# Value products two steps behind the scores, one unit of maxima per group on other engines, and stores by chunk

## The diff under test

- In all three softmax attentions the values of a step are multiplied two steps later, after the first scores of that step. The order of scores and units within a step is new: the first unit's two heads stand between scores 1, 2 and 3, the second unit follows the last scores.
- In the two full attentions one unit of 32 in each group but the first (15 per attention) is a side unit. TensorE scores it one head at a time into the banks of the scores, ScalarE copies it to SBUF, and GpSimd takes its maxima by halving, nine levels of subtract, maximum with zero and add.
- In the linear attention the denominators get their 1e-6 from ScalarE, the partial sums have two buffers, and the quotients of a chunk come one tile later on VectorE.
- The result is stored by four DMAs, each after its chunk's sum, within the last block, instead of by one DMA in a block of its own.

```diff
     for i, (b, g) in enumerate(groups):
+        if i and not causal:
+            sides.append((max(0, start[i - 1] - GAP), (i, CT - 1, 0, PARTS - 1)))
...
+                    if (i, tt, pair, part) in [side for st, side in sides]:
+                        continue
                     shapes.append((i, tt, pair, part, width, causal and UNIT * part + width == seen))
...
+        for k, (at_step, side) in enumerate(sides):
+            if st in (at_step, at_step + 1):
+                e["jobs"].append(("side", (k, st - at_step)))
...
+        def pe_side(pe, job):
+            k, h = job
...
+            pe.matmul(bank(bank_of[n]), q, keys_of, start=True, stop=True).then_inc(s["filled"], 1)
+        def act_side(act, job):
...
+            act.copy(SIDE[k % 2][:, h, :], bank(bank_of[n])).then_inc(s["drained"], 1)
+        def pool_side(pool, k):
...
+            for level in range(LEVELS):
+                n = UNIT >> (level + 1)
+                if level:
+                    pool.wait_ge(s["tree"], 3 * (LEVELS * k + level))
+                pool.tensor_tensor(now[:, :, 0:n], now[:, :, 0:n], now[:, :, n:2 * n], ALU.subtract).then_inc(s["tree"], 1)
+                pool.wait_ge(s["tree"], 3 * (LEVELS * k + level) + 1)
+                pool.tensor_scalar(now[:, :, 0:n], now[:, :, 0:n], 0.0, None, ALU.max).then_inc(s["tree"], 1)
+                pool.wait_ge(s["tree"], 3 * (LEVELS * k + level) + 2)
+                dst = now[:, :, 0:n] if n > 1 else mx_[:, i % 2, tt, 2 * pair:2 * pair + 2, part:part + 1]
+                pool.tensor_tensor(dst, now[:, :, 0:n], now[:, :, n:2 * n], ALU.add).then_inc(s["tree"], 1)
...
         def dve_maxima(dve, i, u_end):
             dve.wait_ge(s["max"], u_end)
+            if sides and i:
+                dve.wait_ge(s["tree"], 3 * LEVELS * sum(1 for st, side in sides if side[0] <= i))
...
                         pe_scores(pe, st, 0)
-                        if first is not None:
-                            pe_unit(pe, first, (1,))
+                        if st >= 2:
+                            pe_values(pe, st - 2)
                         pe_scores(pe, st, 1)
                         if first is not None:
                             pe_unit(pe, first, (0,))
                         pe_scores(pe, st, 2)
-                        if second is not None:
-                            pe_unit(pe, second, (1,))
+                        if first is not None:
+                            pe_unit(pe, first, (1,))
                         pe_scores(pe, st, 3)
                         if second is not None:
-                            pe_unit(pe, second, (0,))
-                        if st:
-                            pe_values(pe, st - 1)
+                            pe_unit(pe, second)
                     elif st == n_steps:
+                        pe_values(pe, st - 2)
                         pe_values(pe, st - 1)
...
+                if tag == "second":
+                    for c in range(CHUNKS):
+                        sp.wait_ge(s["acc"], 2 * CHUNKS + c + 1)
+                        sp.dma_start(out[0, CHUNK * c:CHUNK * c + CHUNK, :].rearrange("(t p) d -> p t d", p=P),
+                                     X[:, CHUNK * c:CHUNK * c + CHUNK].rearrange("p (t d) -> p t d", d=D)).then_inc(s_out, 16)
+                    sp.wait_ge(s_out, 16 * CHUNKS)
...
                 def quotients(c):
-                    dve.tensor_scalar(DEN, red[:, :, DH], 1e-6, None, ALU.add).then_inc(s["den"], 1)
-                    dve.wait_ge(s["den"], done + 1)
-                    dve.reciprocal(RDEN, DEN).then_inc(s["den"], 1)
+                    dve.wait_ge(s["eps"], c + 1)
+                    dve.reciprocal(RDEN, DEN).then_inc(s["rden"], 1)
```

More of the change, by code:

```diff
@@ L56, in attention_schedule @@
     steps = [(i, kt) for i, (b, g) in enumerate(groups) for kt in range(keys[b])]
-    units, made = [], [0.0]
+    units, made, sides = [], [0.0], []
     for i, (b, g) in enumerate(groups):
+        if i and not causal:
+            sides.append((max(0, start[i - 1] - GAP), (i, CT - 1, 0, PARTS - 1)))
         shapes = []
@@ L102, in attention_schedule @@
         hand[tail + 1 + k] = op or ("", 0)
-    return keys, groups, start, steps, units, early, sched, hand, tail
+    return keys, groups, start, steps, units, sides, early, sched, hand, tail
 def build(nc, x, a_wq, a_wk, a_wv, a_wo, l_wqkv, l_bqkv, l_wo, l_bo, ln1_g, ln1_b, f_wqkv, f_bqkv,
@@ L406, in attention @@
         s = phase_sems("attention", (*(f"spread{n}" for n in range(3)), "st", "mv", "ve", "rstd", "xh", "turned", "xt", "qk", "a0", "r1", "a1", "a2k", "a2q", "vp", "vt", "u",
-                                     "filled", "drained", "score", "max", "part", "minus", "rows", "pv", "kept", "rcp", "done", "masked", "bv", "bvo", "bo", "uve", "ur",
+                                     "filled", "drained", "score", "max", "part", "minus", "rows", "pv", "kept", "rcp", "done", "masked", "bv", "bvo", "bo", "tree",
                                      *(f"g_{n}" for n in HAND), *(f"h_{n}" for n in HAND)))
-        keys, groups, start, steps, units, early, sched, hand, tail = attention_schedule(causal)
+        keys, groups, start, steps, units, sides, early, sched, hand, tail = attention_schedule(causal)
         n_steps, n_groups = len(steps), len(groups)
@@ L660, in pool_residual @@
         def pool_residual(pool):
-            pool.tensor_scalar(VE[:, :], var, 1e-5, None, ALU.add).then_inc(s["uve"], 1)
-            pool.wait_ge(s["uve"], 1)
+            pool.tensor_scalar(VE[:, :], var, 1e-5, None, ALU.add).then_inc(s["u"], 1)
+            pool.wait_ge(s["u"], 1)
             if ready:
@@ L667, in pool_residual @@
                 pool.wait_ge(s["xh"], TILES)
-            pool.tensor_tensor(RSTD[:, :], VE[:, :], MHALF[:, :], ALU.pow).then_inc(s["ur"], 1)
-            pool.wait_ge(s["ur"], 1)
+            pool.tensor_tensor(RSTD[:, :], VE[:, :], MHALF[:, :], ALU.pow).then_inc(s["u"], 1)
+            pool.wait_ge(s["u"], 2)
             for i in range(TILES):
@@ L672, in pool_residual @@
                                    ALU.subtract, ALU.mult).then_inc(s["u"], 1)
-            pool.wait_ge(s["u"], TILES)
+            pool.wait_ge(s["u"], TILES + 2)
             u = U[:, :].rearrange("p (t d) -> p t d", d=D)
@@ L686, in attention, with pe_spread_done @@
         spread_seen, drained_seen = set(), [0]
-        def pe_unit(pe, u, heads=(1, 0)):
+        def pe_spread_done(pe, j, keys_chunk, queries_chunk):
+            for w, c in ((0, keys_chunk), (1, queries_chunk)):
+                if ("spread", (w, j, c)) in place:
+                    if place["spread", (w, j, c)] >= drained_seen[0]:
+                        drained_seen[0] = place["spread", (w, j, c)] + 1
+                        pe.wait_ge(s["drained"], drained_seen[0])
+                elif batch_of(w, j, c) not in spread_seen:
+                    spread_seen.add(batch_of(w, j, c))
+                    pe.wait_ge(s[f"spread{batch_of(w, j, c)}"], n_batch[batch_of(w, j, c)])
@@ new lines, in attention @@
+        SIDE = [arena(16384 + 2 * UNIT * i, 2 * UNIT).rearrange("p (h k) -> p h k", h=2) for i in range(2)]
+        LEVELS = UNIT.bit_length() - 1
+        def pe_side(pe, job):
+            k, h = job
+            i, tt, pair, part = sides[k][1]
+            b, g = groups[i]
+            n = place["side", job]
+            bank_free(pe, n)
+            pe_spread_done(pe, 2 * g + pair, part, b)
+            q = qt_[half(h, MROW), 2 * g + pair, CHUNK * b + P * tt:CHUNK * b + P * tt + P]
+            keys_of = kt_[half(h, MROW), 2 * g + pair, UNIT * part:UNIT * part + UNIT]
+            pe.matmul(bank(bank_of[n]), q, keys_of, start=True, stop=True).then_inc(s["filled"], 1)
@@ new lines, in act_side @@
+        def act_side(act, job):
+            k, h = job
+            n = place["side", job]
+            act.wait_ge(s["filled"], n + 1)
+            if k >= 2 and h == 0:
+                act.wait_ge(s["tree"], 3 * LEVELS * (k - 1))
+            act.copy(SIDE[k % 2][:, h, :], bank(bank_of[n])).then_inc(s["drained"], 1)
+        def pool_side(pool, k):
+            i, tt, pair, part = sides[k][1]
+            now = SIDE[k % 2]
+            pool.wait_ge(s["drained"], place["side", (k, 1)] + 1)
+            for level in range(LEVELS):
[8 more added lines that the diff above has]
+                pool.tensor_tensor(dst, now[:, :, 0:n], now[:, :, n:2 * n], ALU.add).then_inc(s["tree"], 1)
@@ L689, in pe_unit @@
+        def pe_unit(pe, u, heads=(0, 1)):
             i, tt, pair, part, width, diagonal = units[u]
             b, g = groups[i]
-            if heads[0] == 1:
+            if heads[0] == 0:
                 if u >= 2:
                     pe.wait_ge(s["max"], u - 1)
[L694 to L702, removed]
+                pe_spread_done(pe, 2 * g + pair, part, b)
@@ L714, in pe_unit @@
                                         start=False, stop=m == 1)
-            if heads[-1] == 0:
```

(62 more changed lines are left out.)

## What the kernel has to compute

```python
x = x + causal_attention(layernorm(x))          # softmax(q k^T * scale, causal) v, out @ Wo.T
x = x + ffn(layernorm(x))                       # below
x = x + linear_attention(layernorm(x))          # running sums of elu(k)+1 times v
x = x + ffn(layernorm(x))

def ffn(x):
    xn = ln(x)                                  # full attention, no mask
    scores = einsum('bqhd,bkhd->bhqk', q, k) / sqrt(dh)
    x = x + softmax(scores) @ v @ Wo + bo
    ...                                         # one of 8 experts per token, and a residual MLP
    return x + ff

# linear attention, per head
output = context / (norm[..., None] + 1e-6)
```

## Baseline

| | |
|---|---|
| time, median of 3 runs | 2262.11 us (2260.2 to 2266.39) |
| the profiled execution | 2258.21 us, its span 2256.5 us, mean granted TensorE clock 0.95 |
| busy, share of the span | TensorE 2009.4 us (89%), VectorE 1813.2 (80%), ScalarE 1621.8 (72%), GpSimd 323.1 (14%) |
| causal attention | about 60 to 520 us of the span |
| first full attention | about 520 to 1130 us |
| linear attention | about 1300 to 1400 us |
| second full attention | about 1440 to 2120 us |

### One profiled run, no edit

How to read it: one execution, slowest core, us unless ns; L and a number is a source line. 1 busy time by engine, 2 the same in 40 slices (tenths; PEclk the granted TensorE clock), 3 DMA queues, 4 the chain that set the end, 5 groups by cost and what they waited for, 6 DMA issues and landing times. The chain is left out here.

```text
span 2256.5 us, 37131 instructions
## 1 busy us (share of the span) xinstructions
PE 2009.4 (89%) x13792; PEld 678.6 (30%) x13801; DVE 1813.2 (80%) x2234; ACT 1621.8 (72%) x3297; POOL 323.1 (14%) x590
## 2 busy tenths in 40 slices
PE   6878999977999999999987966789999999999876
PEld 3322222331222222222236743312222222222375
DVE  7778899639999999999923478799999999997333
ACT  5667888763888888888873421458888888888533
POOL 2211101132000000000013256500000000000122
PEclk9989999997999999999998979879999999999888
DMA  4310000003000000000011100230000000001011
GB/s 104 74 25 2 2 1 2 1 10 61 11 1 1 1 1 1 1 1 1 1 43 51 39 5 1 29 52 2 1 1 1 1 1 1 1 1 39 6 59 54
DMA packets 42232, 39.04 MB, mean 17 GB/s; under 512 B 6086, under 2 KB 34851, under 8 KB 42067
## 3 DMA queue, kind: packets, MB, share of 16 engines
q1 hardware_dynamic: 40018, 32.63, 7.1%
q0 software_dynamic: 2048, 4.20, 0.6%
HBM read 14.52 MB, written 7.86 MB: 10 GB/s over the span
## 5 line engine op out<-in xcount | busy, mean ns | idle before, releaser
L782 DVE TENSOR_REDUCE MX<-PS 128x2 f32<-128x1024 f32 (+2 forms) x1344 | 1526.7, 1181 | 107.7 <-PE PS L710 71.2
L840 ACT ACTIVATE AR<-PS 128x512 f32<-128x512 f32 (+2 forms) x2688 | 1349.6, 589 | 210.1 <-PE PS L730 208.3
L710 PE MATMUL PS<-KT,QT 48*128 48x512 bf16 (+3 forms) x2688 | 844.5, 386 | 65.1 <-DVE MX L782 53.8
L730 PE MATMUL PS<-QT,KT 51*128 51x512 bf16 (+2 forms) x2688 | 800.7, 378 | 44.5 <-ACT AR L840 11.7
L743 PE MATMUL PS<-AR,V 128*9 128x512 f32 (+3 forms) x5376 | 688.7, 584 | 3.2 <-ACT AR L840 2.2
L730 PEld LDWEIGHTS PS<-QT,KT 51*128 51x128 bf16 x2688 | 202.8, 94 | 779.4 <-ACT AR L840 646.5
L710 PEld LDWEIGHTS PS<-KT,QT 48*128 48x128 bf16 x2688 | 187.9, 94 | 310.3 <-DVE MX L782 288.9
L743 PEld LDWEIGHTS PS<-AR,V 128*9 128x9 f32 x5376 | 80.1, 88 | 161.3 <-issue 136.2
L801 POOL CAST MP<-NM 128x16 bf16<-128x16 f32 x48 | 9.5, 199 | 744.3 <-DVE NM L789 744.3
L828 POOL TENSOR_TENSOR XH<-AR,RC 128x128 f32<-128x128 f32 x48 | 19.5, 407 | 605.6 <-PE PS L730 480.5
L1350 ACT ACTIVATE AR<-PS,AR 128x128 f32<-128x128 f32 x192 | 54.4, 372 | 41.9 <-PE PS L1402 41.9
(11 more groups left out here) (217 smaller groups left out, 1342.1 us busy)
## 6 DMA issues: line engine op xcount, KB each, us to landing
KT<-AR SPq DMA_DIRECT2D x36, 128.0 KB
QT<-AR SPq DMA_DIRECT2D x48, 96.0 KB
QT<-in_L_ffn_W_dram SPq DMA_DIRECT2D x2, 2048.0 KB, 8.3
AR<-slot_in_dram SPq DMA_DIRECT2D x12, 256.0 KB, 4.3
slot_out_dram<-AR SPq DMA_DIRECT2D x48, 64.0 KB, 1.5
W2S<-in_L_ffn_W_dram SPq DMA_DIRECT2D x8, 256.0 KB, 4.9
slot_in_dram<-AR SPq DMA_DIRECT2D x1, 1536.0 KB, 7.3
QT<-AR SPq DMA_DIRECT2D x96, 6.0 KB
```

What stands on the lines that cost most here:

```text
L710: ins = pe.matmul(dst, q, k, start=True, stop=not diagonal)
L730: pe.matmul(dst[:, lo:CHUNK], k, q, start=True, stop=True).then_inc(s["filled"], 1)
L782: dve.tensor_reduce(mx_[:, i % 2, tt, 2 * pair:2 * pair + 2, part], src, AX.X, ALU.max).then_inc(s["max"], 1)
L840: act.activation(dst, bank(bank_of[n])[:, lo:CHUNK], ACT.Exp, scale=SCALE).then_inc(s["drained"], 1)
```

## Expected

The prediction took VectorE's score reductions to bound the full attentions and summed 2262 - 24 (full attentions) - 3 (causal) - 2 (linear) - 3 (store) = 2230 us, 8 in 10 between 2206 and 2258.

## Measured

Slower: a run takes 1.5% more time than it did.

The changed kernel takes 2296.89 us (median of 3 runs, 2296.85 to 2299.84) against 2262.11 before: 1.015 times as long, 95% interval 1.0127 to 1.0174, where 2230 us was forecast. The profiled span grew by 38.6 us, from 2256.5 to 2295.1, though VectorE works 33 us less (1779.8 after, 1813.2 before).

The account below looks back on a forecast made before the run.

Parts of the forecast that it names:

- In the full attentions VectorE sets the pace.: Full attentions: VectorE reduces scores for 481.2 of 500 us, so one of 32 reductions fewer saves at most 35 us.
- the gain of 24 us: Full attentions: two thirds of the at most 35 us from taking 30 reductions off VectorE's path.
- The copies fit only if the 0.31 us waits can be filled; scores ahead of values, with a lag of two, do that.: Full attentions: ScalarE needs 35.9 us a group with two 0.59 us copies, VectorE 37; reordering fills ScalarE's waits.
- The copy of a group's finished sums waits for a later value product, about 0.5 us.: End of a group: the reordering delays this copy, costing about 0.5 us of ScalarE time by estimate.
- The way to a slower time that the prediction gave, 2284 us: TensorE limits 160 causal steps and side copies starve VectorE about 1 us a group: 2262 + 32 + 30 - 35 - 5; slower 0.11.
- The small terms: Outside the full attentions: 3 us off the causal attention, 2 off the linear attention, 3 off the final store.
- The store by chunks: End of the kernel: storing by chunk leaves only a quarter for last, saving 3 us.
- the 3 us: Causal attention: no reduction goes, but smoother feeding may give 3 us.
- The linear attention's 2 us: Linear attention: its four quotients lose an add and a wait each, saving some 2 us.

## Review

### Why the prediction was wrong

The forecast was 2230 us, faster than the 2262.11 us of before; measured were 2296.89 us, slower by 34.8 us.

**Main cause.** A plain step of the attentions isn't paced by VectorE but by a loop through TensorE, ScalarE and the three PSUM banks of the scores: values 0.98 us, the next score on its way to ScalarE 0.42, its exponential and the restart of the score that waits for its bank 0.65, the start of the next values 0.32, together 2.37 us. With half of the reductions left out of the kernel before, the step stayed at 2.37 us and the group of 16 steps went from 39.29 to 39.24 us. With half of them left out and a fourth bank for the scores, the step fell to 1.96 us and the time from 2239 to 2055 us (one run each). The change takes 30 reductions away, which the loop doesn't feel, and puts two ScalarE copies with their scores into it in each of these groups. A full group went from 39.29 to 40.72 us. With the unit simply dropped and no copies it was 39.75 us (2271.93 us in all), so 0.97 of the 1.43 us are the two copies, and 0.46 are the reordering, which lengthens the steps with other jobs at a group's end. The two full attentions grew by about 39 us together, the span of the profiled execution by 38.6.

**"In the full attentions VectorE sets the pace."** This step failed, and it carried the gain of 24 us. VectorE was busy for 481 of 500 us, but its two reductions (2 x 1.18 us) and the loop happened to take the same 2.37 us a step, and a share of busy time doesn't tell which of the two sets it. The Trainium skill, Perfetto Trace Analysis, section "Identifying the Most-Contended Engine", says that the engine with the highest occupancy is the one to optimise first. Here VectorE was that engine in the stretch read, it lost one reduction in 32, and the plain step did not change; the measurement decides. The Trainium skill, Perfetto Trace Analysis, section "Optimization Strategy", fits better: "Consistent bubbles" on the engine that should be saturated can mean that there isn't enough SBUF or PSUM for the next tile. ScalarE's 0.31 us in every step was such a bubble, and with half of the reductions left out a fourth bank removed it (0.0 us before 591 exponentials). With all 32 units VectorE would probably be the next limit once the loop is open, since 31 or 32 reductions at 1.18 us each need 36.6 or 37.8 us of a group; that wasn't tried.

**"The copies fit only if the 0.31 us waits can be filled; scores ahead of values, with a lag of two, do that."** The condition was right, and the claim failed. One score moved ahead of the values, but four still stand between two value products and still share three banks, so the chain is the same one with other numbers: the wait is 0.30 us after as before, the step 2.37 us. A wait inside a closed loop is no room: with the side units but the old order in a step, the side steps were 2.86 and 3.32 us in place of 2.38 and 2.72, 1.08 us a group, and the kernel took 2287.25 us; with the side jobs each in a step of its own, these steps were 2.86 us too.

**"The copy of a group's finished sums waits for a later value product, about 0.5 us."** Right in kind and size: in a plain full group it waits 0.51 us, where before it waited in only 3 of 48 groups, and the steps around the context cost 1.33 us over plain ones, not 0.96. In the causal attention, where only the reordering acts, groups of 16 steps went from 38.77 to 39.15 us.

**What the prediction did not see in the reordering.** The row job, which transposes the next group's maxima, used to stand behind a step's value products; now it stands ahead of them, right behind the last unit, before VectorE and GpSimd have the maxima ready. With the side units removed and the new order kept, TensorE waits 0.98 us there, the row step is 3.71 us, the group 40.60 and the time 2303.76 us. In the changed kernel the dropped unit makes the maxima earlier and hides this wait. So neither half of the change is a gain alone: the reordering costs 1.31 us a group, the side units 1.08, both together 1.43.

**The way to a slower time that the prediction gave, 2284 us.** The direction came true by another cause. It named TensorE, losing a paired start of 0.2 us in each of 160 causal steps, as the new limit; the causal attention took 408.2 us from first to last value product, against 410.1. Its other half, that the side copies are not absorbed and cost about 1 us a group, is what happened; but its sum still took off 35 us for VectorE's reductions, which didn't come, and added 32 us for TensorE, which didn't come either. That it lies within 13 us of the measured time is luck.

**The small terms.** The store by chunks gave what was forecast: from the last sum to the end 2.7 us, not 5.9. In the causal attention 1.9 of the 3 us came, 408.2 for 410.1 us. The linear attention's 2 us came and were lost again, by one trace each: from its first product on VectorE to its last quotient it took 54.4 us, not 59.3 (what share of that is the adds and waits isn't shown). But ScalarE's first copy for the output projection now stands behind its last denominators, TensorE waits 4.03 us for it, and from the last quotient to the last output sum 11.7 us pass instead of 4.9, at a granted clock of 0.58 instead of 1.00. Together that is 66.1 us after and 64.1 before.

### What to carry to other kernels

Before work is moved off the busiest engine, follow one steady step around. If the waits close on themselves through a fixed number of buffers, the length of that loop can be the step, even when some engine is busy for just as long. In this kernel the idle gap of 0.31 us in it was not room for more work: each copy put on it cost its full 0.49 us. A cheap test is to leave out half of the suspected engine's work and see whether the step moves; if it doesn't, look for the buffer that closes the loop. Here turning the order of the loop did not open it; one more buffer did, with half of the reductions left out.

### What was not expected of the hardware

After TensorE had waited 9.24 us for GpSimd, in the run with the side jobs apart, its clock was down. The table by stretch of that run (us, busy time and instructions of PE, PEld, DVE, ACT and POOL, granted clock, DMA share, GB/s):

```profile
1835.00:1852.00 17.00, 7.57 (x50) 1.65 (x49) 8.51 (x8) 8.00 (x16) 12.74 (x31) 0.83 0.00 0
1852.00:1858.00 6.00, 5.80 (x33) 1.35 (x34) 1.80 (x2) 3.20 (x6) 0.15 (x1) 0.62 0.01 2
```

The granted clock is 0.62 in the 6 us behind the wait, a mean between its levels of 1.2 and 2.4 GHz, and the first value product there took 1.89 us, not 1.05. So this long wait cost a little more than its own length: the step was 12.32 us and the next 3.49, not 2.86 and 2.37. A short wait can be followed by the same: with the reordering alone, TensorE waited 1.49 us at the end of the second full attention, and the granted clock was 0.50 from 2118 to 2124 us. The waits of 0.98 us in the groups before left it at 1.00; what made the difference no run shows.
